# Masks per step and a base built head by head in a two-layer graph-attention kernel

## The chip, the core and the metric

The kernel runs on one core of one Trainium2 chip. The metric is device microseconds of one execution. Before the change the median of three runs is 2315.84 us (2314.34 to 2318.28). The engines are called as the profile calls them: PE (matrix products), DVE (vector engine), ACT (scalar engine), POOL (the engine that issues the indirect gathers here) and SP (which issues the plain transfers).

## What is computed

Two layers of graph attention with two heads over 3125 nodes of 128 features and 100000 edges sorted by destination. Cut to what matters, one layer is:

```
xl = (h @ Wl + bl).reshape(n, 2, 128);  xr = (h @ Wr + br).reshape(n, 2, 128)
e = leaky_relu(xl[src] + xr[dst], 0.2)
score = einsum('ehd,hd->eh', e, att)
ex = exp(score - segment_max(score, dst)[dst])
out = segment_sum(xl[src] * (ex / segment_sum(ex, dst)[dst])[..., None], dst)
x = x + out @ proj_W + proj_b
x = x + gelu(layer_norm(x) @ W1 + b1) @ W2 + b2
```

with `h` the layer norm of `x`, and a last layer norm over the sum of the input and the result.

## The kernel before

The edges are cut into 391 units of 256 edges (`NU`), a unit into two tiles of 128 edges (`K`, one edge a partition), and two units make one step (`M`), so a layer's pass over the edges, `edge_pass`, has 196 steps. The destinations of a tile lie in a window of 32 nodes (`W`), so the scores of a unit are a square of 128 edges by 128 columns: two tiles, two heads, 32 nodes. A column that isn't the edge's own node must be pushed out of the maximum; the mask `diff` does that: it is 1 where the node number of a column (`row_no`, 64 columns for two heads) is not the edge's node (`cyc_t`, one number for each edge and tile), else 0.

Each engine runs its own instruction list in the order in which the code writes it. In one step:

- POOL (line 957) issues four indirect gathers, one a tile, which bring 128 rows of the table `xl` (and of the scores' linear part, one number for each head in column `D + 1`) into a ring `rows` of 24 units.
- PE turns the rows and adds the `xr` part by a one-hot product (lines 1074, 1077), then the scores: first `base` is turned into PSUM (line 1053), then the products with `att` are added (line 1058). Later it makes the sums of weighted rows (line 1143).
- ACT applies the relu (line 1168), copies the scores out (`hold_s`, line 1239) and takes the exponentials (line 1245).
- DVE begins the step with `acc` (two running sums, line 1417), then `lowest` (six kinds of small, mutually dependent instructions, lines 1308 to 1327, ending in `peak`), then `bases` (line 1338), then the one-hots of the next step (line 1285), then work on the nodes that are finished. At the end of a step `slots_of` (line 1348) loads two numbers into registers, by which the next step's `acc` finds its place.

`differ` (line 1293) makes the masks of eight units, that is four steps, at a time: 128 x 1024 values of type bf16 by one instruction with two tensor inputs. `bases` makes a unit's `base` by one instruction with two tensor inputs: mask times a large number plus the scores' linear part. `diff` is a ring of 16 units.

Every 128 nodes make a tile, 25 in a pass, whose attention output goes through projection and MLP in small stages that `nodes(i, k)` spreads over the steps. In the first layer the stages 15 to 17 split the next layer's `xr` into three bf16 parts: ACT rounds (line 1273), DVE takes the rest (`rest`, line 1532), ACT rounds again (line 1276), DVE takes what is left (line 1536).

Of the kernel before, what the change touches and what calls it, by code (L numbers as in the profile page):

```python
# [10 lines left out]
BF16 = mybir.dt.bfloat16  # L11
I32 = mybir.dt.int32
I16 = mybir.dt.int16
ALU = mybir.AluOpType
# [3 lines left out]
P = 128  # L18
N, D, H, L, MLP, E = 3125, 128, 2, 2, 512, 100000
# [4 lines left out]
K = 2  # L24
UE = K * P
NU = -(-E // UE)
UJ = -(-NU // P)
ULAST = E - (NU - 1) * UE
W = 32
S = 16  # L30
HW = H * W
# [3 lines left out]
M = 2  # L35
ROWS = 24
TILE = 16
NO = -(-(NU + 1) // M)
RING = 16
# [5 lines left out]
RC = D + 2  # L45
PAD = 1 << 13
BIG = 2.0 ** 100
# [402 lines left out]
def hold(eng, semaphore, value, gate=None):  # L450


    if isinstance(value, int) and value <= 0:
        return
    eng.wait_ge(semaphore, value)
    if gate is not None:
        eng.sem_inc(gate)
# [25 lines left out]
def row_bc(ap, n):  # L483

    return ap.unsqueeze(2).to_broadcast([ap.shape[0], ap.shape[1], n])
# [267 lines left out]
def of_step(w):  # L753


    return [u for u in range(w * M, w * M + M) if 0 <= u < NU]
# [19 lines left out]
def edge_pass(nc, sb, sem, ps, wts, s, layer):  # L776

    last = layer == L - 1
    w, wn = wts[layer], wts[min(layer + 1, L - 1)]
# [6 lines left out]
    diff_ready = sem("diff_ready")  # L786
    base_ready = sem("base_ready")
# [56 lines left out]
    else:  # L844
# [8 lines left out]
        hi_ready = sem("hi_ready")  # L853
        rest_ready = sem("rest_ready")
# [5 lines left out]
    rows = sb("rows", [P, ROWS, K, H, RC], F32)  # L860
# [1 line left out]
    oh = sb("oh", [3 * W, 2 * M, UE], BF16)  # L862
    xrw = sb("xrw", [3 * W, 4 * M, HD], BF16)
    lz = sb("lz", [P, M, H * UE], F32)
    diff = sb("diff", [P, RING * K, HW], BF16)
    base = sb("base", [P, 2 * M, K * H, W], F32)
    hold_s = sb("hold_s", [P, 4 * M, P], F32)
    low = sb("low", [P, M], F32)
# [42 lines left out]
    else:  # L911
# [4 lines left out]
        xrf = two("xrf", [HD])  # L916
        rest = two("rest", [HD])
        split = two("split", [3, HD], BF16)

    HALF = RING // 2  # L920
    STEPS = NO + 7
    END = node_step(NT - 1) + 19

# [16 lines left out]
    def nodes(i, at):  # L940


        return [t for t in range(NT) if node_step(t) + at == i]
# [5 lines left out]
    with nc.Block() as block:  # L949
# [329 lines left out]
        def _(v):  # L1279
            def one_hot(i):  # L1280

                for u in of_step(i):
                    if u % RELS == 0 or u == of_step(i)[0]:
                        v.wait_ge(rel_in[u % RING // RELS], (u // RING + 1) * 16)
                    m = v.tensor_scalar(oh[:, u % (2 * M), :], relb[:, u % RING, :], s["win_col"][0:3 * W, 0:1], None,  # L1285
                                        ALU.is_equal)
                m.then_inc(oh_ready, 1)

            def differ(c):

                o = c % 2 * HALF
                n = min(HALF, NU - c * HALF)
                v.tensor_tensor(diff[:, o * K:(o + n) * K, :],
                                s["row_no"][:, :].unsqueeze(1).to_broadcast([P, n * K, HW]),
                                row_bc(s["cyc_t"][:, c * HALF * K:(c * HALF + n) * K], HW), ALU.not_equal
                                ).then_inc(diff_ready, 1)

            def lowest(b):

# [30 lines left out]
            def bases(i):  # L1330

                new = of_step(i)
                for u in new:
                    v.wait_ge(rows_in[u % ROWS], (u // ROWS + 1) * (16 * K))
                    v.wait_ge(diff_ready, u // HALF + 1)
                    hold(v, score_ready, i - 1)
                    o = u % RING * K
                    m = v.scalar_tensor_tensor(base[:, u % (2 * M), :, :],  # L1338
                                               diff[:, o:o + K, :].rearrange("p t (h w) -> p (t h) w", h=H), BIG,
                                               rows[:, u % ROWS, :, :, :].rearrange("p t h c -> p (t h) c"  # L1340
                                                                                   )[:, :, D + 1:RC
                                                                                     ].to_broadcast([P, K * H, W]),
                                               ALU.mult, ALU.add)
                m.then_inc(base_ready, 1)

            def slots_of(b):
# [62 lines left out]
            for i in range(END):  # L1409
# [72 lines left out]
                        m.then_inc(row_ready, 1)  # L1482
                if of_step(i - 2):
                    lowest(i - 2)
                for c in range(1, -(-NU // HALF)):
                    if c * HALF in of_step(i + 1):
                        hold(v, base_ready, -(-(c - 1) * HALF // M))
                        differ(c)
                if of_step(i):
                    bases(i)  # L1490
                if of_step(i + 1):
                    hold(v, z_ready, (i - 1) * M + M)
                    one_hot(i + 1)
                first, second = nodes(i, 4), nodes(i, 12)
                if first:
                    t = first[0]
# [30 lines left out]
                    v.scalar_tensor_tensor(ge[t % 2][:, :, :].rearrange("p c n -> p (c n)"), arg[t % 2][:, :], 1.0,  # L1527
                                           am[t % 2][:, :], ALU.add, ALU.mult).then_inc(gelu_ready, 1)
                if not last:
                    for t in nodes(i, 16):  # L1530
                        v.wait_ge(hi_ready, t + 1)
                        v.tensor_tensor(rest[t % 2][:, :], xrf[t % 2][:, :], split[t % 2][:, 0, :], ALU.subtract
                                        ).then_inc(rest_ready, 1)
                    for t in nodes(i, 17):
                        v.wait_ge(mid_ready, t + 1)
                        v.tensor_tensor(split[t % 2][:, 2, :], rest[t % 2][:, :], split[t % 2][:, 1, :], ALU.subtract
                                        ).then_inc(split_ready, 1)
# [43 lines left out]
```

## Time and profile before

| | |
|---|---|
| median of the runs | 2315.84 us |
| the profiled execution's own time | 2314.73 us |
| its span | 2313.1 us |
| PE busy | 1820.4 us (79%) |
| DVE busy | 1664.2 us (72%), 6686 instructions |
| ACT busy | 1340.5 us (58%) |
| POOL busy | 1603.5 us (69%), 1656 instructions |

Busy time is the time in which at least one instruction of the engine runs; work that only an engine's sequencer does (waits, loads of registers) is not in it. Idle time stands beside the instruction that ended it, with what released that instruction; "issue" means that the profile shows nothing that it waited for. The first pass over the edges is the stretch from 130 to 1158 us, the second from 1237 to 2242 us, by the first and last gathers on POOL.

### The profile page before, as it was taken

The numbers are of one execution on the slowest core, as the hardware profiler recorded it, in microseconds if no ns is written. First come the engines' busy times: TensorE is split into PE (matmuls) and PEld (weight loads), VectorE is DVE, ScalarE is ACT, GpSimd is POOL, SyncE is SP. The second block draws the span as 40 slices with busy tenths as digits, with TensorE's granted clock in tenths as the row PEclk, the third lists the DMA queues.
The fourth block names the chain that finished last, engine by engine and source line by source line (L and its number), as shares of the span: only waits on it lengthen the run. The fifth ranks groups of instructions, "written<-read, shape, count | busy, mean of one in ns | idle before, by whom it ended". The sixth has DMA issues, their size and how long they took to land. (4 is left out here: it accounts for less than half of the span.)

```text
span 2313.1 us, 75334 instructions
## 1 busy us (share of the span) xinstructions
PE 1820.4 (79%) x22500; PEld 1283.5 (55%) x22500; DVE 1664.2 (72%) x6686; ACT 1340.5 (58%) x3455; POOL 1603.5 (69%) x1656
## 2 busy tenths in 40 slices
PE   1557888888888888888864788888888878888884
PEld 1135666566556565566642465665656656566663
DVE  6746777777777777777763677777777777777774
ACT  2424566666666666656752456656666666665664
POOL 1477777777777777777704777777777777777750
PEclk6868999999999999999976899999999999999996
DMA  1555555555555555555504555555555555555540
GB/s 57 162 147 141 148 155 148 154 151 148 155 153 150 152 149 155 147 146 158 140 21 112 146 144 145 156 144 148 146 147 155 149 145 149 148 158 146 152 109 9
DMA packets 227668, 320.57 MB, mean 139 GB/s; under 512 B 47889, under 2 KB 157574, under 8 KB 227270
## 3 DMA queue, kind: packets, MB, share of 16 engines
q0 software_dynamic: 75072, 208.30, 34.4%
q1 hardware_dynamic: 152198, 107.47, 15.8%
q8 instruction: 187, 3.06, 0.5%
q14 instruction: 211, 1.73, 0.2%
HBM read 295.61 MB, written 19.99 MB: 136 GB/s over the span
## 5 line engine op out<-in xcount | busy, mean ns | idle before, releaser
L957 POOL DMA_INDIRECT rows<-table,src_t x1564 | 1556.5, 995 | 482.8 <-issue 474.8
L1074 PE MATMUL psum<-ident,rows 128*128 128x128 f32 x3128 | 529.0, 294 | 66.0 <-DMA rows<-table,src_t 65.5
L1239 ACT COPY hold_s<-psum 128x256 f32<-128x256 f32 x392 | 145.6, 371 | 746.1 <-PE psum L1058 740.3
L1168 ACT ACTIVATE lz<-psum 128x512 f32<-128x512 f32 x782 | 465.7, 596 | 77.9 <-PE psum L1077 77.7
L1143 PE MATMUL psum<-rows,wgt 128*32 128x129 f32 x6256 | 263.5, 286 | 286.7 <-DVE acc L1417 258.6
L1074 PEld LDWEIGHTS psum<-ident,rows 128*128 128x128 f32 x3128 | 350.4, 146 | 220.1 <-issue 138.4
L1417 DVE SCALAR_TENSOR_TENSOR acc<-acc,keep,psum 128x129 f32 x782 | 272.2, 348 | 276.9 <-issue 206.2
L1143 PEld LDWEIGHTS psum<-rows,wgt 128*32 128x32 f32 x6256 | 161.0, 111 | 375.7 <-issue 277.7
L1058 PE MATMUL psum<-lz,att_w 128*32 128x128 f32 x6256 | 343.9, 293 | 0.0
L1077 PE MATMUL psum<-oh,xrw 96*128 96x256 bf16 x1564 | 311.8, 281 | 0.0
L1338 DVE SCALAR_TENSOR_TENSOR base<-diff,rows 128x128 f32<-128x128 bf16 x782 | 203.5, 291 | 124.4 <-DMA rows<-table,src_t 113.7
L1245 ACT ACTIVATE ex<-hold_s,peak 128x128 f32<-128x128 f32 x782 | 271.1, 396 | 6.9 <-DVE peak L1327 6.2
L1053 PE MATMUL psum<-ident,base 128*128 128x128 f32 x782 | 241.8, 309 | 18.7 <-ACT lz L1168 16.8
L1285 DVE TENSOR_SCALAR oh<-relb,win_col 96x256 bf16<-96x256 int16 x782 | 196.1, 301 | 5.5 <-DMA relb<-rel_d 5.3
L1058 PEld LDWEIGHTS psum<-lz,att_w 128*32 128x32 f32 x6256 | 125.2, 110 | 119.7 <-issue 75.5
L1308 DVE TENSOR_REDUCE low<-hold_s 128x2 f32<-128x256 f32 x392 | 162.2, 414 | 12.1 <-ACT hold_s L1239 11.2
L1053 PEld LDWEIGHTS psum<-ident,base 128*128 128x128 f32 x782 | 112.5, 144 | 104.9 <-issue 53.8
L1077 PEld LDWEIGHTS psum<-oh,xrw 96*128 96x128 bf16 x1564 | 159.3, 102 | 11.4
L1114 PE MATMUL psum<-stg,sel 128*32 128x129 f32 x2400 | 157.2, 277 | 2.2 <-ACT stg L1256 1.3
L1159 PE MATMUL psum<-ident,ex 128*128 128x128 f32 x782 | 157.7, 284 | 0.0
L1180 ACT COPY wgt<-psum 128x256 f32<-128x256 f32 (+1 forms) x392 | 143.1, 365 | 1.8 <-PE psum L1159 1.8
L1114 PEld LDWEIGHTS psum<-stg,sel 128*32 128x32 f32 x2400 | 140.3, 110 | 4.6 <-issue 2.3
(252 smaller groups left out, 2105.5 us busy)
## 6 DMA issues: line engine op xcount, KB each, us to landing
xrw<-xr_split SPq DMA_DIRECT2D x782, 48.0 KB
relb<-rel_d SPq DMA_DIRECT2D x194, 192.0 KB
rows<-table,src_t POOLq DMA_INDIRECT x1564
xr_split<-split SPq DMA_DIRECT2D x50, 192.0 KB, 2.0
table<-row SPq DMA_DIRECT2D x50, 130.0 KB
x_mid<-x SPq DMA_DIRECT2D x25, 64.0 KB
xo<-x_mid SPq DMA_DIRECT2D x25, 64.0 KB
xo<-in_x_dram SPq DMA_DIRECT2D x24, 64.0 KB
```

The lines of the kernel that those rows point to most:

```text
L957: pool.indirect_dma_start(rows[:, u % ROWS, t, :, :].rearrange("p h c -> p (h c)"), None, s["tables"][layer][0:NP, :], bass.IndirectOffset ...
L1053: pe.matmul(out, base[:, u % (2 * M), :, :].rearrange("p c w -> p (c w)"), s["ident"][:, :], is_transpose=True, start=True, stop=False, sk ...
L1058: m = pe.matmul(out[o:o + W, :], w["att_w"][:, h * W:h * W + W], lz[:, u % M, h * UE + t * P:h * UE + t * P + P], start=False, stop=True, ...
L1074: pe.matmul(z[:, o:o + P], rows[:, u % ROWS, t, h, 0:D], s["ident"][:, :], is_transpose=True, start=(h == 0 and t == 0), stop=False, skip_ ...
L1077: m = pe.matmul(z[:, h * UE:h * UE + UE], xrw[:, place(u), h * D:h * D + D], oh[:, u % (2 * M), :], start=False, stop=(h == H - 1), skip_g ...
L1114: mm = pe.matmul(bank(t)[m * W:m * W + W, h * (D + 1):h * (D + 1) + D + 1], s["sel"][:, h, c, :], stg[t % 2][:, 2 * m + c, :], start=(c == 0),
L1143: m = pe.matmul(ps[5][o:o + W, c:c + D + 1], wgt[:, (u + 1) % (2 * M), o:o + W], rows[:, u % ROWS, t, h, 0:D + 1], start=True, stop=True)
L1168: act.activation(lz[:, u % M, :], ps[u % M][:, :], ACT.Relu).then_inc(lz_ready, 1)
L1245: m = act.activation(ex[:, (u + 1) % (2 * M), :], hold_s[:, place(u), :], ACT.Exp, bias=peak[:, place(u + 1):place(u + 1) + 1], scale=-1.0)
L1285: m = v.tensor_scalar(oh[:, u % (2 * M), :], relb[:, u % RING, :], s["win_col"][0:3 * W, 0:1], None, ALU.is_equal)
L1338: m = v.scalar_tensor_tensor(base[:, u % (2 * M), :, :], diff[:, o:o + K, :].rearrange("p t (h w) -> p (t h) w", h=H), BIG, rows[:, u % RO ...
L1417: m = v.scalar_tensor_tensor(a, a, s["keep"][:, u:u + 1], ps[5][:, c:c + D + 1], ALU.mult, ALU.add)
```

## The change

- The masks are made each step for the next step alone: `differ(i + 1)` issues, for each unit and tile, one instruction on 128 x 64 values with one tensor input (`row_no`) and one number a partition (`cyc_t`). The ring `diff` shrinks from 16 units to 4. It stands behind the next step's one-hots; before, the instruction for eight units stood ahead of `bases` in one step of four.
- `bases` makes a unit's `base` by four instructions, one for each tile and head, on 128 x 32 values with one tensor input (the mask), a constant and one number a partition (the linear part in `rows`).
- `rest` (first layer) moves from the end of the step to the place between `bases` and the one-hots.

```diff
-    diff = sb("diff", [P, RING * K, HW], BF16)
+    diff = sb("diff", [P, 2 * M * K, HW], BF16)
-            def differ(c):
-                o = c % 2 * HALF
-                n = min(HALF, NU - c * HALF)
-                v.tensor_tensor(diff[:, o * K:(o + n) * K, :],
-                                s["row_no"][:, :].unsqueeze(1).to_broadcast([P, n * K, HW]),
-                                row_bc(s["cyc_t"][:, c * HALF * K:(c * HALF + n) * K], HW), ALU.not_equal
-                                ).then_inc(diff_ready, 1)
+            def differ(g):
+                for u in of_step(g):
+                    for t in range(K):
+                        m = v.tensor_scalar(diff[:, u % (2 * M) * K + t, :], s["row_no"][:, :],
+                                            s["cyc_t"][:, u * K + t:u * K + t + 1], None, ALU.not_equal)
+                m.then_inc(diff_ready, 1)
...
-                    v.wait_ge(diff_ready, u // HALF + 1)
+                    v.wait_ge(diff_ready, i + 1)
                     hold(v, score_ready, i - 1)
-                    o = u % RING * K
-                    m = v.scalar_tensor_tensor(base[:, u % (2 * M), :, :],
-                                               diff[:, o:o + K, :].rearrange("p t (h w) -> p (t h) w", h=H), BIG,
-                                               rows[:, u % ROWS, :, :, :].rearrange("p t h c -> p (t h) c"
-                                                                                   )[:, :, D + 1:RC
-                                                                                     ].to_broadcast([P, K * H, W]),
-                                               ALU.mult, ALU.add)
+                    o = u % (2 * M) * K
+                    for t in range(K):
+                        for h in range(H):
+                            m = v.tensor_scalar(base[:, u % (2 * M), t * H + h, :], diff[:, o + t, h * W:h * W + W], BIG,
+                                                rows[:, u % ROWS, t, h, D + 1:RC], ALU.mult, ALU.add)
...
-                for c in range(1, -(-NU // HALF)):
-                    if c * HALF in of_step(i + 1):
-                        hold(v, base_ready, -(-(c - 1) * HALF // M))
-                        differ(c)
                 if of_step(i):
                     bases(i)
+                if not last:
+                    for t in nodes(i, 16):
+                        v.wait_ge(hi_ready, t + 1)
+                        v.tensor_tensor(rest[t % 2][:, :], xrf[t % 2][:, :], split[t % 2][:, 0, :], ALU.subtract
+                                        ).then_inc(rest_ready, 1)
                 if of_step(i + 1):
                     hold(v, z_ready, (i - 1) * M + M)
                     one_hot(i + 1)
+                    hold(v, base_ready, i)
+                    differ(i + 1)
```

DVE's list at a step early in the first pass in which the kernel before makes masks (`peak` is the end of `lowest`, `oh` the one-hots, TENSOR_LOAD and ISA the loads of registers):

```order
L1327 TENSOR_TENSOR peak<-nxt,nm 64x2 x2
L1293 TENSOR_TENSOR diff<-row_no,cyc_t 128x1024
L1338 SCALAR_TENSOR_TENSOR base<-diff,rows 128x128 x2
L1285 TENSOR_SCALAR oh<-relb,win_col 96x256 x2
L1348 TENSOR_LOAD tab_a
```

In the three steps that follow it the row of line 1293 is missing and the others stand as here.

DVE's list at any step of the changed kernel, the same stretch:

```order
L1325 TENSOR_TENSOR peak<-nxt,nm 64x2 x2
L1338 TENSOR_SCALAR base<-diff,rows 128x32 x8
L1284 TENSOR_SCALAR oh<-relb,win_col 96x256 x2
L1292 TENSOR_SCALAR diff<-row_no,cyc_t 128x64 x4
L1344 TENSOR_LOAD tab_a
```

Two instructions a step, and a third in each fourth step, have become twelve in every step; the masks now stand between the one-hots and the loads of registers.

## Rows read from the trace of the kernel before

**Rows 1.** One line's instructions, line 957: ns min/median/max, then who waited (us, times).

```profile
L957 POOL DMA_INDIRECT rows<-table,src_t x1564: 942/946/2150, 129.9 to 2241.1; - x196
  issue: 474.8, 1549
  PE psum L1143: 4.3, 14
```

**Rows 2.** Longest waits of DVE, 200 to 1160 us: us in total, times, longest us.

```profile
DVE acc L1417 <- issue: 93.9, 119, 1.2
DVE base L1338 <- DMA rows<-table,src_t: 36.4, 29, 2.8
```

**Rows 3.** The same, 1300 to 2245 us.

```profile
DVE base L1338 <- DMA rows<-table,src_t: 36.1, 41, 3.0
```

**Rows 4.** Groups by line: count, busy us, mean ns, idle before and releasers.

```profile
L957 POOL DMA_INDIRECT rows<-table,src_t x1564 | 1556.5, 995 | 482.8 <-issue 474.8 <-PE psum L1143 4.3 <-POOLq L129 3.7
L1417 DVE SCALAR_TENSOR_TENSOR acc<-acc,keep,psum 128x129 f32 x782 | 272.2, 348 | 276.9 <-issue 206.2 <-DVE acc L1417 60.8 <-PE psum L1143 5.7
L1338 DVE SCALAR_TENSOR_TENSOR base<-diff,rows 128x128 f32<-128x128 bf16 x782 | 203.5, 291 | 124.4 <-DMA rows<-table,src_t 113.7 <-issue 1.1
L1285 DVE TENSOR_SCALAR oh<-relb,win_col 96x256 bf16<-96x256 int16 x782 | 196.1, 301 | 5.5 <-DMA relb<-rel_d 5.3
L1293 DVE TENSOR_TENSOR diff<-row_no,cyc_t 128x1024 bf16<-128x1024 f32 (+1 forms) x98 | 120.6, 1231 | 3.0
```

**Rows 5.** Timeline of DVE, two steps: start us, us, line, op, count.

```profile
335.90 0.35 DVE L1503 TENSOR_SCALAR xn<-x,mean,rstd 128x128 f32<-128x128 f32 x1
336.16 0.34 DVE L1516 TENSOR_SCALAR xn<-x,mean,rstd 128x128 f32<-128x128 f32 x1
337.36 0.35 DVE L1417 SCALAR_TENSOR_TENSOR acc<-acc,keep,psum 128x129 f32 x1 [0.86 <-issue]
...
339.76 1.23 DVE L1293 TENSOR_TENSOR diff<-row_no,cyc_t 128x1024 bf16<-128x1024 f32 x1
340.90 0.49 DVE L1338 SCALAR_TENSOR_TENSOR base<-diff,rows 128x128 f32<-128x128 bf16 x2
341.30 0.54 DVE L1285 TENSOR_SCALAR oh<-relb,win_col 96x256 bf16<-96x256 int16 x2
341.70 0.34 DVE L1417 SCALAR_TENSOR_TENSOR acc<-acc,keep,psum 128x129 f32 x1
```

**Rows 6.** Timeline of DVE behind the first pass, numbers for the second.

```profile
1199.43 0.41 DVE L1360 TENSOR_SCALAR at_x<-at_x,step 1x391 f32<-1x391 f32 x1
1199.77 0.40 DVE L1362 TENSOR_SCALAR at_s<-at_s,step 1x391 f32<-1x391 f32 x1
1200.10 0.14 DVE L1363 SCALAR_TENSOR_TENSOR win_col<-step,win_col 128x1 f32<-128x1 f32 x1
1200.17 0.19 DVE L1365 TENSOR_SCALAR fresh<-fresh,sign 128x1 f32<-128x1 f32 x1
1200.29 0.20 DVE L1367 SCALAR_TENSOR_TENSOR row_no<-step,row_no 128x64 f32<-128x64 f32 x1
```

**Rows 7.** One line's instructions, line 1285: ns min/median/max.

```profile
L1285 DVE TENSOR_SCALAR oh<-relb,win_col x782: 268/277/506, 132.1 to 2242.3; 96x256 bf16<-96x256 int16 x196
```

**Rows 8.** Timelines of POOL and DVE around 360 us.

```profile
359.47 0.95 POOL L957 DMA_INDIRECT rows<-table,src_t  x1 [0.30 <-issue]
360.72 1.81 POOL L957 DMA_INDIRECT rows<-table,src_t  x1 [0.30 <-issue]
...
360.48 1.23 DVE L1293 TENSOR_TENSOR diff<-row_no,cyc_t 128x1024 bf16<-128x1024 f32 x1
```

**Rows 9.** Timelines of ACT and DVE in a step with `rest`.

```profile
606.23 0.39 ACT L1273 CAST split<-xrf 128x256 bf16<-128x256 f32 x1
...
611.31 0.42 DVE L1532 TENSOR_TENSOR rest<-xrf,split 128x256 f32<-128x256 f32 x1
```

More of the change, by code:

```diff
@@ L918, in edge_pass @@
         split = two("split", [3, HD], BF16)
-    HALF = RING // 2
     STEPS = NO + 7
@@ L1529, in _ @@
                 if not last:
[L1530 to L1533, printed above, removed]
                     for t in nodes(i, 17):
```

## The prediction

> **What bounds the kernel now.** I read the views in this order: one line's instructions for the gathers, the waits of DVE in each pass, the groups by line, then timelines. The gathers first. POOL issues 1564 of them, 946 ns at the median, and is idle 474.8 us between them, about 0.30 us each, for nothing that the profile shows; on another engine (PE's sums, which free the ring) it waited 14 times for 4.3 us in all [rows 1]. So POOL issues without a break through both passes, and the passes take as long as its list. A step is four gathers; the mean of one is 995 ns [rows 4], so 4 x (0.995 + 0.30) = 5.2 us a step.
>
> DVE runs close behind. In the passes behind their first 60 us or so it waits for gathered rows 36.4 us [rows 2] and 36.1 us [rows 3], 73 us in 392 steps, 0.19 us a step. That is how much longer a step of DVE can get before DVE takes over as the bound. The whole of the same wait is 113.7 us [rows 4]; the 41 us outside these two stretches belong mostly to the start of the passes and stay. DVE's busy share of 72% hides this, because DVE also stands still where its own sequencer is late: `acc` waits 206.2 us for "issue", 273 times [rows 4], 0.75 us each. That is no slack: behind the node work the next `acc` comes 0.86 us after the last instruction, while in a step with the long mask instruction there is no such gap [rows 5]. I read it as the two loads of registers at the end of the step, which run beside the engine if enough work is queued and are exposed if not.
>
> **The change part by part.** The sum is made against the profiled execution's own 2314.7 us, which is 1.1 us under the median of the runs; I leave that difference out.
>
> *Removed.* Starts in a row price what an instruction costs the ones behind it. Two `base` instructions go from 340.90 to 341.30, 0.20 us each; the mask instruction from 339.76 to 340.90, 1.14 us [rows 5]. There are 782 and 98 [rows 4]: 156 + 112 = 268 us of DVE.
>
> *Added.* 782 units x 4 = 3128 instructions on 128 x 32 values and 782 x 2 = 1564 on 128 x 64, all with one tensor input and one number a partition. The nearest rows are the updates behind the first pass. On one value such an instruction takes 0.12 us from start to start (1200.17 to 1200.29); on 391 values 0.34 and 0.33 us [rows 6]. So 0.12 us fixed and (0.335 - 0.12) / 390 = 0.00055 us a value: 0.138 us for 32 and 0.155 us for 64. The one-hots, which have the same form on 256 values, fit with 0.20 us each [rows 5]. Sum: 3128 x 0.138 + 1564 x 0.155 = 432 + 242 = 674 us. Bounds: the fixed part at 0.07 us, as for the two-input instruction at 1200.10 that has no such number apart [rows 6], gives 439 us; the value at 1.14 / 1024 = 0.0011 us, as the mask instruction pays, gives 782 us. I take 674, since its row has the same form. Net: +406 us.
>
> *Delays at the start of an instruction.* One-hots have a median of 277 ns [rows 7] and a mean of 301 [rows 4], so 24 ns on 0.20 us, 12%, are lost, I think to POOL. On 674 us that is 80 us; the bounds are 0 and 4692 x 24 ns = 113 us.
>
> *The gap ahead of `acc`.* With four masks of 0.155 us between the one-hots and the loads, each step has 0.6 us more queued when the loads begin. Gaps behind plain steps should shrink; those behind node work stay, because the loads still wait for its last instruction. I count 100 of the 273 as such (two steps for each of the 50 tiles), leaving about 126 us, and take half, -60 us; the bounds are 0 and -206 us.
>
> *The waits and the moved rest.* `differ(i + 1)` waits for the `base` of the step before, done several microseconds earlier on the same engine: nothing. Behind it stand the loads and the next `acc`, for which PE's sums wait, so a wait here would hurt. `bases(i)` waits for masks that are made a step earlier: nothing. `rest` needs ACT's rounding, which ends at 606.62 while `rest` starts at 611.31 [rows 9]; a microsecond or so earlier it still finds it done. It delays the one-hots of 25 steps by about 0.4 us, and PE uses those in the following step: nothing, with 25 x 0.4 = 10 us as the price if it were not hidden.
>
> *Sum.* +406 + 80 - 60 = +426 us on DVE. The first 73 us fill the waits for rows; the remaining +353 us lengthen the passes, as DVE becomes the bound and POOL now waits for the ring. 2314.7 + 353 = 2668 us.
>
> The Trainium skill, "VectorE: DVE Perf Modes", its section on the TRN2 errata, prices an instruction from SBUF to SBUF at 58 cycles of 0.96 GHz plus the values over the mode's factor. As an estimate from that page, at a factor of two, 32 values cost 77 ns and 64 cost 94 ns, 388 us in all; net +120 - 60 us would fit into the 73 us of slack and DVE would not become the bound. The trace differs: 0.12 us on a single value [rows 6] is already more than either.
>
> **Rivals.**
>
> *POOL stays the bound and gets faster.* A gather that meets the mask instruction is long: 1.81 us, beginning 0.24 us into it [rows 8]. All that gathers take over their median is (995 - 946) ns x 1564 = 77 us [rows 1, 4]. A mask instruction of 1.14 us, with a gather each 1.25 us, catches one about 9 times in 10 and holds it half its length, 0.57 us: 98 x 0.9 x 0.57 = 50 us. If small instructions don't hold POOL and DVE stays hidden, the time is 2314.7 - 50 = 2265 us, 2238 at best. It needs less than 73 us net on DVE: with the fixed part at 0.07 us, 439 - 268 = 171 us, and at least 98 of the 206 us of gaps gone. Against it stands the 0.12 us row. The Trainium skill, "SBUF — State Buffer", section "Who interferes with whom", says that an instruction with one tensor input also contends with GpSimd when it runs in a two-port mode. By that rule the small instructions hold POOL too: 4692 x (0.14 / 1.25) x 0.07 = 37 us taken from the 50, and this case would end near 2300; the 12% that the one-hots lose agrees with it.
>
> *DVE's additions just fit.* The same condition met barely, with the gathers no faster: about 2315 us. It speaks against it that the slack is only 0.19 us a step and twelve instructions replace 2.25 on average.
>
> *The gaps vanish altogether.* If DVE's queue holds all fourteen instructions ahead of the loads, -206 in place of -60: 2522 us. The step with the long mask instruction, which has no gap [rows 5], speaks for it; gaps behind node work against it.
>
> *The values run one, not two, at a time.* 782 us added: +514 + 80 - 60 - 73 = +461, 2776 us; with all delays and no gap closed, +514 + 113 - 73 = +554, 2869 us. The 391-value rows speak against it.
>
> **How the numbers follow.** DVE as the bound, between 2440 (no delays, all gaps gone: 406 - 206 - 73 = +127) and 2780, the vanished gaps and the slower values' usual price included: 0.80, likeliest 2668. Above that: 0.10. POOL the bound and faster: 0.07. Just fitting: 0.03. A measurement of this kernel tells about 0.2% from no change. So slower 0.90, same 0.03, faster 0.07. The range takes the first case nearly whole, 2450 to 2780; the faster cases and the end above stay out.
>
> **What would show it.** Right: two groups of 3128 and 1564 instructions on DVE of about 0.2 us each by the row; DVE's busy time up by some 400 us; its wait for rows gone but for the start of a pass; POOL waiting for PE's sums in hundreds of microseconds instead of 4.3; POOL's mean gather below 995 ns and yet no gain. Start to start near 0.14 us within a unit's four `base` instructions is the term that carries most. Wrong: starts 0.08 us apart, POOL still without waits and DVE still waiting for rows; or all gaps ahead of `acc` closed, which puts it near 2520 us; or another engine, PE above all, ending most of DVE's waits.

## The result and the profile after

The changed kernel takes 2480.41 us in the median of 8 runs (2473.54 to 2484.49), the kernel before 2315.09 us (2312.67 to 2318.28): a ratio of 1.0711, 95% interval 1.0695 to 1.0726. It is 165 us slower. The forecast was 353 us, so the sign is right and the time lies inside the range, but the size is more than twice what was measured.

The page of the changed kernel, its span and the busy time of each engine:

```profile
span 2477.2 us, 79146 instructions
PE 1889.9 (76%) x22500; PEld 1324.8 (53%) x22500; DVE 2072.2 (84%) x10498; ACT 1339.4 (54%) x3455; POOL 1588.3 (64%) x1656
```

DVE's busy time rose from 1664.2 to 2072.2 us, by 408, and the span by 164. So DVE's idle time fell by 244 us. Where it fell is the question of this section. The groups by line that answer to [rows 4] (count, busy us, mean ns, idle before and releasers):

```profile
L956 POOL DMA_INDIRECT rows<-table,src_t x1564 | 1541.2, 985 | 607.6 <-issue 418.8 <-PE psum L1142 185.1 <-POOLq L129 3.7
L1338 DVE TENSOR_SCALAR base<-diff,rows 128x32 f32<-128x32 bf16 x3128 | 515.4, 260 | 39.4 <-DMA rows<-table,src_t 25.9
L1413 DVE SCALAR_TENSOR_TENSOR acc<-acc,keep,psum 128x129 f32 x782 | 269.3, 344 | 146.9 <-issue 81.4 <-PE psum L1142 5.7 <-DVE acc L1413 2.3
L1284 DVE TENSOR_SCALAR oh<-relb,win_col 96x256 bf16<-96x256 int16 x782 | 196.2, 292 | 5.2 <-DMA relb<-rel_d 5.2
L1292 DVE TENSOR_SCALAR diff<-row_no,cyc_t 128x64 bf16<-128x64 f32 x1564 | 293.5, 263 | 0.0
```

- Ahead of `acc` DVE stood idle for 276.9 us before [rows 4] and 146.9 us now: 130 less. The part called "issue" went from 206.2 to 81.4 us.
- Ahead of `base` it was 124.4 us [rows 4] and is 39.4: 85 less. The wait for gathered rows is down to 25.9 us.
- The other 29 us are mostly short waits for ACT's or PE's share of the node work: ahead of `rstd`, `am` and `rden` DVE stood idle for 61.1 us before and 35.3 now. DVE, being later, finds that share done.
- POOL now waits 185.1 us for PE's sums; before it was 4.3 us [rows 1].

408 - 130 - 85 - 29 = 164 us, the growth of the span.

That DVE is the bound stands in its longest waits in the passes, behind their first 60 us or so, as in [rows 2] and [rows 3] (us in total, times, longest us). The first pass, 200 to 1160 us:

```profile
DVE acc L1413 <- issue: 33.6, 40, 1.2
DVE row L1467 <- PE psum L1102: 8.0, 17, 0.9
DVE low L1306 <- ACT hold_s L1238: 5.5, 7, 0.8
DVE rden L1424 <- PE psum L1113: 4.1, 14, 0.3
DVE base L1338 <- DMA rows<-table,src_t: 0.8, 1, 0.8
```

The second, 1400 to 2350 us:

```profile
DVE acc L1413 <- issue: 34.2, 41, 1.2
DVE low L1306 <- ACT hold_s L1238: 5.8, 7, 0.8
DVE base L1338 <- DMA rows<-table,src_t: 2.3, 1, 2.3
```

The wait for rows is one event in each of these stretches, where there were 29 and 41; gathered rows lie ready. PE ends few of DVE's waits, 12.1 us in the first (`row` and `rden`), so it isn't PE that holds DVE up. POOL runs ahead of DVE until the ring of 24 units is full: the last `base` of a pass now ends 35 and 32 us behind the end of the last gather; before the change it was 5 us in both.

In the first pass the gaps ahead of `acc` came 119 times [rows 2] and now come about 40 times. Which of them went is seen in the timeline of DVE, a plain step and then one with node work (start us, us, line, op, count):

```profile
302.99 1.44 DVE L1338 TENSOR_SCALAR base<-diff,rows 128x32 f32<-128x32 bf16 x8
304.19 0.48 DVE L1284 TENSOR_SCALAR oh<-relb,win_col 96x256 bf16<-96x256 int16 x2
304.60 0.73 DVE L1292 TENSOR_SCALAR diff<-row_no,cyc_t 128x64 bf16<-128x64 f32 x4
305.25 0.33 DVE L1413 SCALAR_TENSOR_TENSOR acc<-acc,keep,psum 128x129 f32 x1
...
310.62 0.73 DVE L1292 TENSOR_SCALAR diff<-row_no,cyc_t 128x64 bf16<-128x64 f32 x4
311.27 0.41 DVE L1519 TENSOR_SCALAR am<-am 128x512 f32<-128x512 f32 x1
311.72 0.69 DVE L1522 TENSOR_TENSOR arg<-am 128x512 f32<-128x512 f32 x1
313.19 0.85 DVE L1413 SCALAR_TENSOR_TENSOR acc<-acc,keep,psum 128x129 f32 x2 [0.78 <-issue]
```

Behind the four masks `acc` begins at once; behind the node work it still comes 0.78 us late. The whole trace says the same: before, 167 of the gaps came behind the one-hots, 122.0 us, and 90 behind two lines of the node work (`xn` and `arg`), 74.6 us; now one comes behind the masks, 0.3 us, and 90 behind the node work, 75.1 us.

The same lines give the price of the new instructions: eight `base` instructions take 1.20 us from first start to the one-hots, 0.150 us each, and four masks 0.65 us, 0.1625 us each. The mean durations of 260 and 263 ns in the groups are longer than that, because each instruction begins while the one before still ends.

### The profile page after: what moved, and what is told of

The parts are those of the page before. It is cut to its first block and busy times, and to the rows that moved or that the text cites. A ratio compares the mean times of both kernels' runs of the same rounds, so it can differ in the third digit from the quotient of the medians.

```text
span 2477.2 us, 79146 instructions
## 1 busy us (share of the span) xinstructions
PE 1889.9 (76%) x22500; PEld 1324.8 (53%) x22500; DVE 2072.2 (84%) x10498; ACT 1339.4 (54%) x3455; POOL 1588.3 (64%) x1656
## 5 line engine op out<-in xcount | busy, mean ns | idle before, releaser
L956 POOL DMA_INDIRECT rows<-table,src_t x1564 | 1541.2, 985 | 607.6 <-issue 418.8
L1073 PE MATMUL psum<-ident,rows 128*128 128x128 f32 x3128 | 551.3, 303 | 53.2 <-DMA rows<-table,src_t 53.2
L1338 DVE TENSOR_SCALAR base<-diff,rows 128x32 f32<-128x32 bf16 x3128 | 515.4, 260 | 39.4 <-DMA rows<-table,src_t 25.9
L1073 PEld LDWEIGHTS psum<-ident,rows 128*128 128x128 f32 x3128 | 366.2, 151 | 213.7 <-issue 152.1
L1413 DVE SCALAR_TENSOR_TENSOR acc<-acc,keep,psum 128x129 f32 x782 | 269.3, 344 | 146.9 <-issue 81.4
L1057 PE MATMUL psum<-lz,att_w 128*32 128x128 f32 x6256 | 358.1, 304 | 0.0
L1076 PE MATMUL psum<-oh,xrw 96*128 96x256 bf16 x1564 | 323.9, 290 | 0.0
L1292 DVE TENSOR_SCALAR diff<-row_no,cyc_t 128x64 bf16<-128x64 f32 x1564 | 293.5, 263 | 0.0
L1052 PE MATMUL psum<-ident,base 128*128 128x128 f32 x782 | 249.9, 320 | 14.3 <-ACT lz L1167 13.0
L1158 PE MATMUL psum<-ident,ex 128*128 128x128 f32 x782 | 167.1, 298 | 0.0
```

What stands on the lines that cost most here:

```text
L956: pool.indirect_dma_start(rows[:, u % ROWS, t, :, :].rearrange("p h c -> p (h c)"), None, s["tables"][layer][0:NP, :], bass.IndirectOffset ...
L1052: pe.matmul(out, base[:, u % (2 * M), :, :].rearrange("p c w -> p (c w)"), s["ident"][:, :], is_transpose=True, start=True, stop=False, sk ...
L1057: m = pe.matmul(out[o:o + W, :], w["att_w"][:, h * W:h * W + W], lz[:, u % M, h * UE + t * P:h * UE + t * P + P], start=False, stop=True, ...
L1073: pe.matmul(z[:, o:o + P], rows[:, u % ROWS, t, h, 0:D], s["ident"][:, :], is_transpose=True, start=(h == 0 and t == 0), stop=False, skip_ ...
L1076: m = pe.matmul(z[:, h * UE:h * UE + UE], xrw[:, place(u), h * D:h * D + D], oh[:, u % (2 * M), :], start=False, stop=(h == H - 1), skip_g ...
L1292: m = v.tensor_scalar(diff[:, u % (2 * M) * K + t, :], s["row_no"][:, :], s["cyc_t"][:, u * K + t:u * K + t + 1], None, ALU.not_equal)
```

## The experiments

The theory after the result: DVE's list is now the longest, the added instructions cost about what their row said, and the part of the loss that failed to appear is mostly the gaps ahead of `acc` that the loads of registers had made. Rivals: one half of the change alone carries the loss; the bound is still POOL or has become PE, so that DVE's time is not what counts. All ratios are to the kernel before on the same chip, with the 95% interval; its median was 2312.65 to 2315.79 us in these comparisons.

### One part of the change at a time

**Only `bases`, by four small instructions.** The kernel before with this edit alone:

```diff
-                    m = v.scalar_tensor_tensor(base[:, u % (2 * M), :, :],
...
+                    for t in range(K):
+                        for h in range(H):
+                            m = v.tensor_scalar(base[:, u % (2 * M), t * H + h, :], diff[:, o + t, h * W:h * W + W], BIG,
+                                                rows[:, u % ROWS, t, h, D + 1:RC], ALU.mult, ALU.add)
```

> The eight small base instructions of a step with the old masks of four steps and the rest at its old place. Theory: DVE gets about +290 us of base time, the longer queue closes about 100 us of the gaps ahead of acc, 2200 + 290 - 100 = about 2390 us, DVE the bound, hardly a wait for rows. Rival (the gaps don't close without masks behind the one-hots): 2200 + 290 = 2490 us.

Measured: 2407.1 us, 1.0407 (1.0378 to 1.0437). Groups by line:

```profile
L957 POOL DMA_INDIRECT rows<-table,src_t x1564 | 1582.1, 1012 | 496.9 <-issue 465.9 <-PE psum L1143 27.2 <-POOLq L129 3.7
L1415 DVE SCALAR_TENSOR_TENSOR acc<-acc,keep,psum 128x129 f32 x782 | 271.0, 347 | 167.4 <-issue 97.1 <-PE psum L1143 5.6 <-DVE acc L1415 2.8
```

91 of the 165 us come with `bases` alone, near the 2390 us that the theory expected. The queue of eight in place of two instructions ahead of the one-hots is enough to take most plain gaps away: "issue" is 97.1 us, and 39 of the 167 gaps behind the one-hots are left. The gathers got longer, 1012 ns in the mean against 995 [rows 4]. POOL waits little for PE's sums (27.2 us), yet DVE is the bound: it waits for rows for the last time at 211 us in the first pass and at 1400 us in the second, and the last `base` of a pass ends 33 and 29 us behind the last gather.

**Only the masks, small and each step.** The old `bases` and the old place of `rest`; against the kernel before, the lines at the end of DVE's step:

```diff
-                for c in range(1, -(-NU // HALF)):
-                    if c * HALF in of_step(i + 1):
-                        hold(v, base_ready, -(-(c - 1) * HALF // M))
-                        differ(c)
                 if of_step(i):
                     bases(i)
...
                     one_hot(i + 1)
+                    hold(v, base_ready, i)
+                    differ(i + 1)
```

> The small masks of each step behind the one-hots, with the old two-input base and the rest at its old place. Theory (two lists, the longer one sets the time: POOL's gathers at 2315 us, DVE's list about 100 us shorter before): DVE gets about +125 us of mask time and loses about 130 us of gaps ahead of acc, so its list stays shorter than POOL's, POOL stays the bound and loses the long holds by the old mask instruction: 2270 to 2305 us, faster than before. Rival (every instruction added to DVE lengthens the step, since the engines follow one another closely): about 2315 + 125 = 2440 us.

Measured: 2320.94 us, 1.0024 (1.0011 to 1.0037). The expected gain did not come. Groups by line:

```profile
L957 POOL DMA_INDIRECT rows<-table,src_t x1564 | 1519.4, 971 | 491.2 <-issue 471.5 <-PE psum L1143 16.0 <-POOLq L129 3.8
L1416 DVE SCALAR_TENSOR_TENSOR acc<-acc,keep,psum 128x129 f32 x782 | 272.0, 348 | 185.2 <-issue 102.6 <-DVE acc L1416 60.8 <-PE psum L1143 5.6
L1337 DVE SCALAR_TENSOR_TENSOR base<-diff,rows 128x128 f32<-128x128 bf16 x782 | 198.2, 291 | 56.1 <-DMA rows<-table,src_t 43.3 <-issue 0.2
```

The gathers did become shorter, by 37 us in all (1556.5 to 1519.4). But DVE, busy 1814.3 us, had to do without most of its wait for rows (113.7 to 43.3 us), and POOL met the full ring (16.0 us): the shorter list of POOL was of no use, as DVE's was now as long. DVE waits for rows for the last time at 247 and 1363 us, some 120 us into each pass. The expectation had counted 125 us of mask time and 130 us of closed gaps; the masks took 164 us more, from start to start (277 against 113), and the gaps gave 104.

**Only the moved `rest`,** against the kernel before (its old place falls away):

```diff
                 if of_step(i):
                     bases(i)
+                if not last:
+                    for t in nodes(i, 16):
+                        v.wait_ge(hi_ready, t + 1)
+                        v.tensor_tensor(rest[t % 2][:, :], xrf[t % 2][:, :], split[t % 2][:, 0, :], ALU.subtract
+                                        ).then_inc(rest_ready, 1)
                 if of_step(i + 1):
```

> The kernel before with the rest moved ahead of the one-hots, nothing else. Theory: DVE's work is the same and POOL is the bound; where the rest followed the gelu instruction directly a gather was held through both (1.66 us at 356.25), some 12 us in all, so 2303 to 2316 us. Rival (the one-hots of these 25 steps come later and PE waits): 2320 to 2325 us.

Measured: 2314.98 us, 0.9999 (0.9987 to 1.0011). It costs and gives nothing.

**The masks each step, but by one instruction with two tensor inputs** (128 x 256 values, behind the one-hots), against the kernel before:

```diff
+                new = of_step(g)
+                o, n = new[0] % (2 * M) * K, len(new) * K
+                v.tensor_tensor(diff[:, o:o + n, :],
+                                s["row_no"][:, :].unsqueeze(1).to_broadcast([P, n, HW]),
+                                row_bc(s["cyc_t"][:, new[0] * K:new[0] * K + n], HW), ALU.not_equal
+                                ).then_inc(diff_ready, 1)
```

> The old two-input form of the masks, but 256 values for one step at a time, behind the one-hots; base and rest as before. Theory: a hold of 0.3 us in place of 1.14 us catches fewer gathers and holds them shorter, DVE's list gets +25 us of masks and loses the gaps ahead of acc that the masks now cover: 2270 to 2295 us. Rival (what the old mask instruction costs POOL is made up elsewhere, or four short holds cost as much as a long one): 2310 to 2320 us.

Measured: 2301.68 us, 0.9937 (0.9918 to 0.9956), a little short of the gain expected. DVE is busy 1687.9 us, only 24 more than before.

Alone, the small masks cost 5 us; on top of the small `base` instructions they and the moved `rest` cost 73 (2407.1 to 2480.4 us), since DVE is the bound by then.

### Is it DVE's list?

**The masks twice,** the second copy into a tile that nobody reads:

```diff
                     for t in range(K):
+                        v.tensor_scalar(spare[:, u % (2 * M) * K + t, :], s["row_no"][:, :],
+                                        s["cyc_t"][:, u * K + t:u * K + t + 1], None, ALU.not_equal)
```

> The changed kernel with every mask instruction issued a second time into a tile that nothing reads: 1564 more instructions of 128 x 64 on DVE, about 0.165 us each, 257 us. Theory (DVE's list is the bound of the changed kernel, instruction for instruction): 2480 + 257, less up to 40 us of gaps ahead of acc that the longer queue still closes: 2695 to 2740 us. Rival (part of DVE's time lies beside waits that the other engines would cause anyway): well under 2650 us.

Measured: 2700.09 us, 1.1684 (1.1666 to 1.1703). The page's busy times, 249 us more of DVE than in the changed kernel:

```profile
PE 2011.6 (75%) x22500; PEld 1397.2 (52%) x22500; DVE 2320.8 (86%) x12062; ACT 1343.0 (50%) x3455; POOL 1606.5 (60%) x1656
```

POOL's longest waits:

```profile
POOL rows L957 <- PE psum L1143: 399.8, 271, 3.8
```

220 us of 249 reach the end, 0.88 of each microsecond. The gaps ahead of `acc` stay (80.3 us, 96 times, against 81.4 us, 97 times): four more instructions queued ahead of the loads no longer change anything, so what is left is behind the node work alone.

**No masks** after the first two steps; all later steps use those masks, and `bases` no longer waits for new ones.

```diff
-                    hold(v, base_ready, i)
-                    differ(i + 1)
+                    if i + 1 < 2:
+                        hold(v, base_ready, i)
+                        differ(i + 1)
```

> The changed kernel with the masks made for the first two steps alone, so the later steps use those masks: 1548 instructions less on DVE, 255 us. Theory (two lists): DVE's list would be 2480 - 255 + 16 for gaps that open again = 2241 us, under POOL's, so POOL is the bound: its 2315 us less the 46 us that the old masks held gathers, plus some 20 us for the small bases: 2280 to 2310 us, with waits for rows of some 80 us or more on DVE. Rival (one list, slope one all the way): 2225 to 2245 us.

Measured: 2332.51 us, 1.0092 (1.0075 to 1.0109), above both expectations. Groups by line:

```profile
L1338 DVE TENSOR_SCALAR base<-diff,rows 128x32 f32<-128x32 bf16 x3128 | 524.8, 262 | 47.3 <-DMA rows<-table,src_t 33.9
L1413 DVE SCALAR_TENSOR_TENSOR acc<-acc,keep,psum 128x129 f32 x782 | 272.3, 348 | 172.2 <-issue 100.4 <-PE psum L1142 5.6 <-DVE acc L1413 1.5
L956 POOL DMA_INDIRECT rows<-table,src_t x1564 | 1514.8, 969 | 505.5 <-issue 464.8 <-PE psum L1142 36.9 <-POOLq L129 3.7
```

DVE waits for rows 33.9 us in all, hardly more than the changed kernel's 25.9, and for the last time at 237 and 1346 us, some 100 us into each pass. So DVE is the bound even here, with a busy time of 1852.9 us. From here to the changed kernel DVE's busy time grows by 219 us and the span by 146: its idle time falls by another 74 us, 25 of them ahead of `acc` and 39 in front of four lines that wait for ACT or PE in the node work and in `lowest` (`am`, `row`, `rden`, `low`). I had expected a sharp change from one bound to the other; it is gradual. Added DVE time counts 0.67 below the changed kernel and 0.88 above it.

### The loads of registers

**The changed kernel with the loads of registers ahead of the node work,** just behind the masks:

```diff
                     differ(i + 1)
+                slots = slots_of(i - 5)
                 first, second = nodes(i, 4), nodes(i, 12)
...
-                slots = slots_of(i - 5)
```

> The changed kernel with the loads of the two registers moved from the end of the step to just behind the masks, ahead of the node work; nothing else. Theory (the 81 us of gaps ahead of acc that are left are the loads waiting behind node work, and DVE is the bound, so closing them shortens the time by as much): 2395 to 2425 us. Rival (these gaps are waits that another engine would fill): 2470 to 2485 us.

Measured: 2380.56 us, 1.0299 (1.0284 to 1.0315). It gave about 100 us, more than expected. Groups by line:

```profile
L956 POOL DMA_INDIRECT rows<-table,src_t x1564 | 1527.5, 977 | 525.3 <-issue 435.2 <-PE psum L1142 86.4 <-POOLq L129 3.7
L1413 DVE SCALAR_TENSOR_TENSOR acc<-acc,keep,psum 128x129 f32 x782 | 268.6, 343 | 71.7 <-issue 6.1 <-PE psum L1142 5.7 <-DVE acc L1413 2.2
```

Of the 97 gaps 7 are left (81.4 to 6.1 us). So "issue" ahead of `acc` was the loads, and what exposed them was the node work between the masks and the loads. Of the 102 us between the two profiled executions 75 are these gaps, some 20 are idle time of DVE elsewhere (9.6 of it ahead of `low`), and 7 are its busy time.

**The same move in the kernel before:**

```diff
                     one_hot(i + 1)
+                slots = slots_of(i - 5)
                 first, second = nodes(i, 4), nodes(i, 12)
...
-                slots = slots_of(i - 5)
```

> The kernel before with the loads of registers moved from the end of the step to just behind the one-hots, nothing else. Theory (POOL's list is the bound before): DVE's gaps ahead of acc shrink from 206 us to 100 or less, its waits for rows grow by as much, and the time stays at 2308 to 2318 us. Rival (the gaps are part of the bound before the change, too, and account for the gain of masks_early): 2260 to 2290 us.

Measured: 2298.74 us, 0.9924 (0.9906 to 0.9942); no change had been expected. Groups by line, then the longest waits ahead of three lines of the node work:

```profile
L957 POOL DMA_INDIRECT rows<-table,src_t x1564 | 1539.2, 984 | 482.9 <-issue 471.8 <-PE psum L1143 7.3 <-POOLq L129 3.7
L1417 DVE SCALAR_TENSOR_TENSOR acc<-acc,keep,psum 128x129 f32 x782 | 270.8, 346 | 194.8 <-issue 126.9 <-DVE acc L1417 60.0 <-PE psum L1143 5.7
```

```profile
DVE am L1521 <- issue: 22.8, 37, 1.1
DVE rstd L1501 <- issue: 21.9, 39, 1.3
DVE ge L1528 <- issue: 21.5, 44, 0.9
```

79 us of gaps ahead of `acc` go, but 66 us of idle time with the same name come up ahead of these three lines, which had none before: with only four instructions queued ahead of them, the loads now delay the node work in place of `acc`. So DVE's waits for rows didn't grow by 79 us, as expected, but by 9 (113.7 to 122.7). POOL is the bound, and the 17 us of time are the gathers: 1556.5 to 1539.2 us. Why the gathers are held less when DVE's work merely stands at other moments is not settled.

### Which version is best

**Small masks, old `bases`, loads early** (with the moved `rest`), against the kernel before; of its edit only the new order behind the one-hots is shown:

```diff
...
                     one_hot(i + 1)
+                    hold(v, base_ready, i)
+                    differ(i + 1)
+                slots = slots_of(i - 5)
                 first, second = nodes(i, 4), nodes(i, 12)
...
```

> The masks of each step behind the one-hots, the old two-input base, the rest ahead of the one-hots, and the loads of registers just behind the masks. Theory (in masks_only the gathers lost 37 us of holds but DVE's list had become as long as POOL's; with 60 to 90 us of gaps gone POOL is the bound again, with the shorter holds): 2265 to 2295 us, faster than the kernel before. Rival (masks_only was not limited by DVE's gaps but by the small masks themselves): 2310 to 2325 us.

Measured: 2258.11 us, 0.9769 (0.9756 to 0.9783): faster than both kernels, and more than expected. Groups by line:

```profile
L957 POOL DMA_INDIRECT rows<-table,src_t x1564 | 1498.3, 958 | 482.9 <-issue 477.6 <-POOLq L129 3.7 <-PE psum L1143 1.5
L1416 DVE SCALAR_TENSOR_TENSOR acc<-acc,keep,psum 128x129 f32 x782 | 271.8, 348 | 121.3 <-DVE acc L1416 60.3 <-issue 41.7 <-PE psum L1143 5.6
L1337 DVE SCALAR_TENSOR_TENSOR base<-diff,rows 128x128 f32<-128x128 bf16 x782 | 205.8, 295 | 91.3 <-DMA rows<-table,src_t 75.8 <-issue 2.2
```

DVE is busy 1810.9 us, as with the masks alone. But with 61 us of gaps less than there (102.6 to 41.7) DVE again waits for rows, 75.8 us, POOL is the only bound, and its shorter gathers count in full.

**The same without the moved `rest`,** against the run just shown:

```diff
-                if not last:
-                    for t in nodes(i, 16):
-                        v.wait_ge(hi_ready, t + 1)
...
                 if of_step(i + 1):
...
```

> masks_early with the rest at its old place: small masks behind the one-hots, loads of registers behind them. Theory (the gain is the holds of the old mask instruction, 46 us, and DVE's shorter list lets it through; the rest gives 0 to 10 us): 2260 to 2275 us. Rival (the rest carries the gain): 2295 us or more.

Measured: 2258.39 us, 0.9745 (0.9726 to 0.9764), 1.6 us under the expected range. The gathers' mean is again 958 ns, so the moved `rest` gives nothing. With this run the two edits stand alone and together: the loads early give 17 us, the small masks cost 5, both give 57. In the gathers, the small masks give 37 us without the early loads (1556.5 to 1519.4) and 40 with them (1539.2 to 1498.9); the rest of the 58 comes with the early loads.

**With `rest` moved again, and the masks by one two-input instruction a step:**

```diff
-                for u in of_step(g):
-                    for t in range(K):
-                        m = v.tensor_scalar(diff[:, u % (2 * M) * K + t, :], s["row_no"][:, :],
-                                            s["cyc_t"][:, u * K + t:u * K + t + 1], None, ALU.not_equal)
...
+                v.tensor_tensor(diff[:, o:o + n, :],
+                                s["row_no"][:, :].unsqueeze(1).to_broadcast([P, n, HW]),
...
```

> masks_early with the masks of a step made by one two-input instruction of 256 values in place of four small ones. Theory (POOL is the bound; in masks_step the 392 masks of 0.34 us still held gathers, 70 us over the median in all, against 19 us in masks_early): 2295 to 2310 us, slower than masks_early. Rival (less DVE work is what counts): at or under 2258 us.

Measured: 2282.39 us, 0.9846 (0.9826 to 0.9865): slower than the small masks as expected, though by less. Groups by line:

```profile
L957 POOL DMA_INDIRECT rows<-table,src_t x1564 | 1532.1, 980 | 482.9 <-issue 471.3 <-PE psum L1143 7.9 <-POOLq L129 3.7
L1293 DVE TENSOR_TENSOR diff<-row_no,cyc_t 128x256 bf16<-128x256 f32 x392 | 161.2, 411 | 0.0
```

Its DVE is busy 121 us less than with the small masks (1689.8 against 1810.9) and it is still 24 us slower: with POOL as the bound, it counts how DVE's instruction holds the gathers, not how long DVE works.

In the six kernels where POOL is the bound, the time follows the gathers' sum. Each is set against the profiled execution before (2314.7 us, gathers 1556.5 us [rows 4]):

| kernel | gathers' busy time, us less | profiled execution, us less |
|---|---|---|
| only the moved `rest` | 6.3 | 4.5 |
| two-input masks each step | 7.0 | 2.8 |
| before, loads early | 17.3 | 17.7 |
| two-input masks, loads early | 24.4 | 27.9 |
| small masks, loads early | 57.6 | 56.3 |
| the same with `rest` moved | 58.2 | 59.0 |

Executions of one kernel differ by several us, so the first two rows show little by themselves. The profiled execution of the second was the longest of its kernel (2311.9 us); the median of that kernel is 14 us under the kernel before.

## Why the prediction was right in sign and wrong in size

The mechanism held; three terms of the sum were mis-sized, all towards a longer time. DVE's own work was put at +486 us and grew by 408, the gaps ahead of `acc` at -60 and fell by 130, the waits that the added work fills at -73 and fell by 114.

**DVE becomes the bound: right.** DVE's wait for rows in the passes went from some 73 us to 3, POOL waits for PE's sums in hundreds of microseconds, and the time answers to DVE work in both directions (2700 us with the masks twice, 2333 without them).

**The added instructions with their delays: a little high.** The forecast had 674 + 80 = 754 us. From start to next start they take 0.150 and 0.164 us in the mean over all, 468 + 257 = 725 us. The one-hots' 12% was too much: 0.164 is 6% over the 0.155 us from the row, 0.150 is 9% over 0.138. The row on 1 and 391 values was a good base. The Trainium skill, "VectorE: DVE Perf Modes", section on the TRN2 errata, gives 58 cycles and the values over the mode's factor, an estimate of 77 and 94 ns at a factor of two; it adds that the fixed part of a single operation measured about 150 cycles, which by the same estimate is 173 and 190 ns. The trace's 150 and 164 ns lie between the two.

**The removed instructions: a little low.** 156 + 112 = 268 us were forecast; from start to start they had been 171 + 113 = 284. The rest of DVE's list also became some 33 us shorter, of which the one-hots give 18: the 167 that stood ahead of a gap took 294 ns to its start, and with work queued behind them they take about 200. The other 15 us are spread over many lines. So DVE's own work grew by 408 us, not by 486. This is 78 us of the miss.

**The gaps ahead of `acc`: the step that failed most plainly.** The prediction counted 100 gaps as staying behind node work, and nearly that is what stayed (97 in all, 81.4 us, 90 of them behind `xn` and `arg`). The rest it put at about 126 us; in the trace the gaps behind the one-hots had been 122.0. Of these it then said "take half", without a row for the half. Practically all of it went: -130 us of idle time in place of -60, 70 us of the miss. The reading of the mechanism was right, as the run with the loads early shows. The evidence for more than half lay in [rows 5], where one long mask instruction ahead of the loads leaves no gap; over the whole trace it leaves none in 60 of the 77 steps of that kind without node work. It stood in the text as a rival, for all gaps together, when it held for the plain steps. That this rival's 2522 us lies nearest to the measured time is in part luck: the gaps behind node work stayed, and its other terms were those of the main sum.

**The slack: too small.** The forecast filled 73 us of waiting for rows. The wait ahead of `base` gave 85 us, since part of the 41 us put down to the passes' start went too, and other short waits on DVE, mostly for ACT and PE in the node work, gave 29. This is 41 us of the miss; 78 + 70 + 41 = 189 = 353 - 164.

**The moved `rest` and the new waits: right.** The first costs 0.9999; ahead of the masks, line 1292, DVE stands idle 0.0 us in all.

**The rivals.** POOL as the bound and faster did not happen in the changed kernel, but its reason was sound: the small masks shorten the gathers by 37 to 40 us where 50 had been worked out, and they pay once DVE has been given room. What the Trainium skill says in "SBUF — State Buffer", section "Who interferes with whom", that a one-input instruction in a two-port mode also contends with GpSimd, was worth 37 us off that gain in the prediction. All that gathers take over their median of 946 ns is 35 us with the small `base` instructions and no masks (969 ns in the mean), 62 us in the changed kernel with 1564 masks beside them (985 ns), and 80 us with the masks twice (997 ns). So small one-input instructions go with longer gathers, by some 12 to 17 ns for each mask, which agrees with the rule; whether they ran in such a mode, no run shows. The changed kernel's gathers are 15 us shorter than before (1556.5 to 1541.2), where the prediction by that rule had 50 - 37 = 13; that this is so close is in part luck, as the place of the loads alone moves such sums by 14 to 21 us.

## What to carry to other kernels

When two engines run close, price an edit on the hidden one by start-to-start times of rows with its own instruction form, and then ask line by line which of that engine's idle times the added work will fill: not only the wait for the bounding engine, but what its sequencer does late and the waits for third engines. If the trace shows a gap absent under one condition, count over the whole trace how often it is absent there, and how many places will meet the condition; don't halve them. If the bounding engine is held up by instructions of another, changing the shape of those instructions pays only after that other engine has been given room; here that room was one line, the loads of registers put ahead of the node work, and the two together take 2.3 to 2.5% off the kernel before. The same line in the kernel before mostly moved the gaps to other instructions, as too little was queued ahead of it.

## What the runs showed of the hardware

- The loads of registers by DVE's sequencer (0.30 us for a load and 0.19 us for its arithmetic, two of each a step) cost nothing when enough work is queued on DVE: in the step of the timeline above the first load begins at 303.4 us, while the third of eight `base` instructions runs, with eleven instructions still between it and its place in the list. In the kernel before, the four `base` and one-hot instructions of a step were not enough: 167 gaps behind them, 0.73 us each. A two-input mask more in each step left 225 gaps of 0.45 us, four small masks more 58 gaps of 0.39 us, and eight small `base` instructions in place of two 39 gaps of 0.42 us.
- A two-input instruction of 0.41 us each step holds the gathers more (980 ns in the mean) than four one-input instructions that take 0.72 us together (958 ns), in otherwise equal kernels.
- The gathers also depend on when DVE works: moving the loads of registers alone takes 14 to 21 us off what the gathers take over their median, in each of four pairs of kernels (before 77 to 60, changed 62 to 48, small masks 40 to 19, two-input masks each step 70 to 53). The cause stays open.
- PE's granted clock over the whole run is 0.902 in the changed kernel, 0.930 before, 0.855 with the masks twice and 0.954 in the fastest version. Between its two levels, 1.2 and 2.4 GHz, that is, as an estimate, about 20, 14, 29 and 9% of the time at the lower one. PE ends only short waits of DVE in the changed kernel (the three longest sums are 15.2 us ahead of `row`, 10.4 ahead of `rden`, 5.7 ahead of `acc`), so I take it as a sign of PE standing still more often, and have no run that separates it.
